# Attention with two-part projections: projections joined in twos on halves of the array, weighings in pairs, orders from a table of places

**Profiler page.** How to read it: one execution, slowest core, us unless ns; L and a number is a source line. 1 busy time by engine, 2 the same in 40 slices (tenths; PEclk the granted TensorE clock), 3 DMA queues, 4 the chain that set the end, 5 groups by cost and what they waited for, 6 DMA issues and landing times.

```text
span 302.4 us, 4278 instructions
## 1 busy us (share of the span) xinstructions
PE 272.4 (90%) x1579; PEld 130.0 (43%) x1579; DVE 197.7 (65%) x227; ACT 176.2 (58%) x214; POOL 157.9 (52%) x143
## 2 busy tenths in 40 slices
PE   8999397598979999999899999999999988899973
PEld 6447244233534444444444454446444433344422
DVE  6485355556777677887577668785876778864113
ACT  3224034456667768676448677674667666655760
POOL 3933639998199999993003069960000399900000
PEclk9999687989999999999999999999999999999999
DMA  7717839739773934399318933695159500101002
GB/s 240 214 44 217 192 53 121 175 61 120 138 245 52 125 37 152 98 117 173 126 69 109 109 83 122 96 121 171 54 86 121 90 2 4 33 3 69 1 0 72
DMA packets 16020, 31.11 MB, mean 103 GB/s; under 512 B 2232, under 2 KB 8248, under 8 KB 14656
## 3 DMA queue, kind: packets, MB, share of 16 engines
...
q10 hardware_dynamic: 832, 0.69, 0.8%
...
## 4 chain that ended last, share of the span: by engine, by line
PE 59%; DVE 18%; DMA 13%; issue 4%; SPq 2%; POOL 1%; ACT 1%; DVEq 0%; ACTq 0%; POOLq 0%
PE o_ps L1018 15%; DVE maxima L660 14%; PE job_ps L794 12%; PE pair_ps L990 11%; PE pair_ps L1003 9%; DMA stack<-qk_scratch 6%; PE job_ps L908 4%; DMA stack<-max_rows 3%; DVE qk_lo L676 2%; DMA w_raw<-wqkvT 2%; DMA qk_scratch<-qk_lo 2%; SPq L313 1%; PE pair_ps L882 1%; PE job_ps L849 1%; PE pair_ps L794 1%
## 5 line engine op out<-in xcount | busy, mean ns | idle before, releaser
L660 DVE TENSOR_REDUCE maxima<-pair_ps 128x2 f32<-128x1024 f32 x128 | 155.5, 1222 | 69.1 <-PE pair_ps L990 69.1
L513 ACT ACTIVATE probs<-pair_ps 128x1024 f32<-128x1024 f32 x128 | 130.8, 1025 | 65.6 <-PE pair_ps L1003 64.9
L990 PE MATMUL pair_ps<-stack 48*128 48x512 f32 x256 | 64.5, 500 | 8.2 <-DMA stack<-qk_scratch 7.6
L1018 PE MATMUL o_ps<-probs,vals 128*32 128x512 f32 x512 | 69.0, 612 | 0.8 <-ACT probs L513 0.8
L1003 PE MATMUL pair_ps<-stack 49*128 49x512 f32 x256 | 57.1, 444 | 9.8 <-DVE maxima L660 7.0
L990 PEld LDWEIGHTS pair_ps<-stack 48*128 48x128 f32 x256 | 24.2, 186 | 56.9 <-issue 40.0
L389 POOL TENSOR_TENSOR vals<-v_new,row 128x256 f32<-128x256 f32 x16 | 11.3, 733 | 48.5 <-ACT v_new L545 48.2
L1003 PEld LDWEIGHTS pair_ps<-stack 49*128 49x128 f32 x256 | 24.4, 187 | 28.3 <-DVE maxima L660 18.8
L488 POOL TENSOR_TENSOR prod<-amap,x_tok 128x1024 f32<-128x1024 f32 x12 | 28.6, 2382 | 0.9
L372 POOL TENSOR_TENSOR x_lo<-x_raw,x_hi 128x1024 fp32r<-128x1024 f32 x3 | 7.1, 2375 | 32.9 <-ACT x_hi L519 32.8
L490 POOL TENSOR_TENSOR y<-y,prod 128x1024 f32<-128x1024 f32 x8 | 19.1, 2382 | 0.6
...
## 6 DMA issues: line engine op xcount, KB each, us to landing
...
x_tok<-x SPq DMA_DIRECT2D x4, 512.0 KB, 14.3
...
```

Source lines behind the costliest of these rows:

```text
L513: nc.scalar.activation(probs[:, t % 4, :, :], ps[:, :, :], ACT.Exp, scale=SCALE).then_inc(exp_done, 1)
L660: nc.vector.tensor_reduce(maxima[:, gg % 2, :, pair, i], pair_ps[SLOT["S", u]][:, :, :], AX_X, ALU.max, negate=True).then_inc(s_reduced, 1)
L990: ins = nc.tensor.matmul(pair_ps[SLOT["S", u]][:, a, :], stack[64 * a:64 * a + ROWS, 0, p, i * P:(i + 1) * P], stack[64 * a:64 * a + ROWS, ...
L1018: ins = nc.tensor.matmul(o_ps[h * VW:(h + 1) * VW, :], vals[:, j, gg % G * HG + h, :], probs[:, (2 * k + h // 2) % 4, h % 2, :], start=(j ...
```

**Old kernel.**

| | us |
|---|---|
| median of 3 runs | 307.48 |
| lowest, highest | 306.29, 308.24 |
| span of the profiled execution, first to last instruction | 302.4 |
| busy in that span: PE, DVE, ACT, POOL | 272.4, 197.7, 176.2, 157.9 |
| granted PE clock, mean of the span | 0.977 |

**Reference program.**

```python
qkv = x @ Wqkv.T + bqkv                      # (4, 512, 3*256), heads of 16
attn = softmax(q @ k.T / sqrt(16))           # (4, 16, 512, 512)
coh = sigmoid(tanh(concat(x, c) @ Wc1.T + bc1) @ Wc2.T + bc2)
mod = attn * coh;  mod = mod / (mod.sum(-1) + 1e-8)
fp = layernorm(relu(c @ We1.T + be1) @ We2.T + be2)
fa = softmax(fp @ sin_table.T)               # one row per batch
mod = 0.79 * mod + 0.21 * fa
x = x + (mod @ v) @ Wout.T + bout
x = x + hamilton(q_left, hamilton(ifft(fft(x) * gate).real, conj(q_right)))
```

**Patch.**

- q0 with k0, q1 with k1, v0 with v1, coh0 with coh1 are done as twos in batches 1 to 3 (`project_two`). Each matmul of 128 rows is cut into two of 64. In phase A the first job works on rows 0 to 63 and the second on rows 64 to 127, in phase B the other way round; both phases add to the same bank. The first job has `o_ps`, the second `job_ps`. Phase A waits for the copies of all head groups weighed so far; the first W behind a two waits until the first job has been read out. In batch 0 the projections stay as they were.
- Every S, T, W and job has a place, a number on the scale of steps; PE, DVE and ACT each sort by it, DVE with lags for some jobs. W come in pairs between an S and a T.
- `probs` has six buffers instead of four; the exponential waits accordingly. The direct weights and `dir_part` lie in the last two of them.
- In the last batch the early output part stands behind tok3.

The core of the diff:

```diff
-JOB_STEPS = {"max0": 9, "max1": 17, "max2": 25, "max3": 33, "coh0": 2, "coh1": 6, "z": 7, "v1": 10, "zt": 11,
...
+RING = 6
+FIRST_AT = {'k0': -2.319,
+ 'dq1': -7.6,
...
+TWO_AT = {('q0', 'k0'): (-17.6, -17.5),
+ ('q1', 'k1'): (-9.365, -8.1),
...
+WEIGH_LAG = [3.55, 1.76]
+DVE_LAG = {'q0': 1.3, 'k0': 2.5, 'q1': 0, 'k1': 0, 'out': 0}
+ON_O = ("q0", "q1", "v0", "coh0")
+def places():
+    table = [(n, "S", n) for n in range(STEPS)] + [(n + LEAD + 0.5, "T", n) for n in range(STEPS)]
+    alone = (STEPS - LEAD) // 2
+    table += [(2 * k + LEAD + 1.5 + (WEIGH_LAG[k % len(WEIGH_LAG)] if k < alone - 2 else ALONE_LAG), "W", k)
+              for k in range(STEPS // 2)]
...
+PE_PLAN = [(kind, what) for _, kind, what in PLACES if kind != "X"]
+DVE_PLAN = [(kind, what) for _, kind, what in sorted(PLACES, key=lambda p: p[0] + lag_of(p[1], p[2], DVE_LAG))]
...
-        probs = sb("probs", [P, 4, 2, S])
+        probs = sb("probs", [P, RING, 2, S])
+        dir_part = probs[:, RING - 2].bitcast(F32R)
+        w_dir = probs[:, RING - 1]
...
-                    wait(act, av_done, t // 2 - 1)
+                    wait(act, av_done, t // 2 - RING // 2 + 1)
...
+            def project_two(two, phase):
+                jobs = [(two[0], two[2]), (two[1], two[2])]
+                b = two[2]
+                if phase == 0:
+                    for job in jobs:
+                        claim(job)
+                    wait(pe, o_raw_done, groups_weighed(two))
+                    pe.wait_ge(x_lo_done, b + 1)
+                    pe.wait_ge(w_split, 6)
+                else:
+                    pe.wait_ge(half_filled, 2 * twos_before(two) + 2)
+                for tile in range(2 if two[0] == "v0" else 1):
+                    for n, (k, a, c) in enumerate(((0, 0, 0), (1, 0, 0), (0, 1, 0), (1, 1, 0), (0, 0, 1), (1, 0, 1))):
+                        for second, job in enumerate(jobs):
+                            r = slice(64 * (second ^ phase), 64 * (second ^ phase) + 64)
...
+                                ins = nc.tensor.matmul(bank(job), w[a][r, k, c0:c0 + P], xs[c][r, b % 2, k, :], **edge)
+                            if n == 3 * KT - 1 and (tile == 1 or job[0][0] != "v"):
+                                ins.then_inc(job_filled if phase else half_filled, 1)
...
+                    if two_before_group(gg):
+                        first, _, b = two_before_group(gg)
+                        pe.wait_ge(*read_out((first, b)))
```

More of the change, by code:

```diff
@@ L44 @@
-LAST_STEPS = {"tok3": 46, "back1": 47, "out0": 48, "out1": 49}
+AT = {'max0': 9.2,
+ 'z': 10.9,
+ 'max1': 17.2,
+ 'zt': 18.664,
+ 'max2': 25.4,
+ 'field': 29.4,
+ 'max3': 33.2,
+ 'tok0': 26.042,
+ 'tok1': 35.7,
+ 'tok2': 41.3,
+ 'back0': 44.2,
+ 'tok3': 49.4,
+ 'back1': 52.058,
+ 'out0': 60.4,
+ 'out1': 66.191}
+FIRST_AT = {'k0': -2.319,
+ 'dq1': -7.6,
+ 'dk1': -3.522,
+ 'q1': 4.085,
+ 'k1': 5.2,
+ 'v0': 1.7,
+ 'v1': 3.274,
+ 'cond': 3.518,
+ 'norms': 4.134,
+ 'coh0': 6.6,
+ 'max0': 7.963,
+ 'fpre': 4.926,
+ 'coh1': 9.092,
+ 'z': 11.7,
+ 'zt': 20.3,
+ 'fpair': 12.2,
+ 'flog': 27.7}
@@ L89 @@
+PLACE = {job: n for n, job in enumerate(ORDER)}
+EVENTS = [(kind, n) for kind, n in PE_PLAN if kind in "ST"]
 ALONE = len(EVENTS) - LEAD
```

173 lines of the change are left out of this document (91 added, 82 removed).

**Effect.** The kernel now needs 2.9% less time.

| | before | after |
|---|---|---|
| median, us | 306.88 (305.84 to 308.24, 4 runs) | 300.98 (297.58 to 302.86, 4 runs) |
| span of the profiled execution | 302.4 | 300.7 |
| ratio of times | | 0.9707, 95% interval 0.9622 to 0.9792 |

The changed kernel is faster, by about 3%; forecast were 293 us in a range of 283 to 303, so the time lies in the range, 8 us above the forecast.

The account below looks back on a forecast made before the run. Transfers bound the start, waits between engines the middle (PE nearest its limit), exponentials the tail; -5.9 - 1.7 - 3.6 - 3.3 + 0.7 - 0.5 = -14.3 on 302.4 gives 288.1, plus 5.1 gives 293 us, range 283 to 303.

Parts of the forecast that it names:

- S113 to S125: Last stretch without projections: 0.7 us slower, 21.7 against 21.05, because tok3 and max2 now stand beside a pair.
- rival 1: Only the start gains; evacuations behind phase B and DVE's starving behind pairs eat the twos' saving; 301.6 us, chance 0.17.
- A batch: Eight four-step cycles from S49, summed by starts of reductions: 60.8 against 64.43 us, a gain of 3.6.
- The start: Up to S16: earlier copy, row maxima and second stack read bring S16 from 57.72 to 51.8, a gain of 5.9 us.
- the 15.6 us: At the start, the time from issue of the second stack read to S16, taken as unchanged.
- Rival 2: The start gains nothing: the second read lands when the queue lets it, not by its issue; 299 us, chance 0.08.
- Half clock after S16: After PE idles 7 us before S16, 2 us of half-speed PE charged to the next cycle.
- The twos: Paired half-row projections: phases of 1.44 us, saving 0.7 us for each of 12 twos, 8.4 us of PE time.
- rivals 3 and 4: In all 24 phases, half-row matmuls run in turn (326 us, chance 0.04), or weight loads are not hidden (307, 0.05).
- rival 4: Weight loads of a half are not hidden: 6 x 0.10 us in each of 24 phases; 307 us, chance 0.05.
- The tail: After S125: W63 some 20.5 us after its reduction rather than 21.9, back1 late by 0.85; net gain 0.5 us.
- The 5.1 us around the span: The old median of 307.48 less the profiled span of 302.4, carried over to turn 288.1 into 293 us.

Follow-up runs that it names:

- tokens_late: The changed kernel with the next batch's x_tok load held until the maxima of that batch's first head group have landed; 292.68 us, ratio 0.9557.
- filler: The changed kernel with four throwaway score tiles on PE ahead of each of T48, T64, T80 and T96; 295.96 us, ratio 0.9664.
- before_late: The kernel before, with only the later x_tok load of tokens_late added; 307.11 us, ratio 1.0051.
- both: tokens_late with the max jobs also placed earlier around the pair of W, so the row maxima are sent sooner; 294.74 us, ratio 0.9542.
- first_max: The kernel before with only the first max job moved, from step 9 to step 7; 304.08 us, ratio 0.9867.
- warm: mixed with 18 throwaway score tiles on PE in the wait ahead of S16; 289.58 us, ratio 0.9425.
- mixed: tokens_late with q and k projected on whole rows, v and coh left as twos; 293.01 us, ratio 0.9551.
- late_single: tokens_late with every second pair of weighings undone, those W standing alone two steps apart; 295.79 us, ratio 0.9625.

**Why the prediction was right, and where it fell short.**

By stretches (differences of the starts of reductions and of the spans, against the kernel before; us):

| stretch | forecast | after | tokens_late |
|---|---|---|---|
| start to S16 | -5.9 | -4.05 | -4.55 |
| S16 to S49 | -1.7 | -0.87 | -1.03 |
| S49 to S81 | -3.6 | +0.95 | -1.93 |
| S81 to S113 | -3.3 | +0.52 | -2.61 |
| S113 to S125 | +0.7 | +2.70 | -0.13 |
| tail | -0.5 | -0.96 | -0.93 |
| sum | -14.3 | -1.7 | -11.2 |

So the 300.98 us are in the range by its width and not by the forecast's sum: rival 1, for which the range had been widened, stood at 301.6.

**The row maxima: the step that failed.** In "A batch" the cycles max0/tok2/z/back0 and q0/k0 stood at 7.1 and 8.9; the max jobs were costed at their time on PE, and what is queued ahead of the landing of their 8 KB was left out. The steps are not what took its cover away: from the sending of T56's rows to that of T64's are 15.00 us (149.69 to 164.69), before 15.21, and before, 4.23 us from sending to T64 were enough. What moved is the bulk. SP works in order, and the second half of `out` stands ahead of the read of the stack and waits for job out1, whose place went from step 62 to 66.2. Before:

```profile
159.87 2.66 SPq L313 DMA_DIRECT2D stack<-qk_scratch  x6
```

```profile
173.24 0.53 ACTq L558 DMA_DIRECT2D stack<-max_rows  x1
```

After, where the second of the two `out` goes out at 153.69:

```profile
140.49 13.59 SPq L390 DMA_DIRECT2D out<-y  x2
154.24 2.68 SPq L379 DMA_DIRECT2D stack<-qk_scratch  x6
```

The read leaves 4.55 us after T56's rows instead of 1.84, so T64's rows go out 10.45 us behind it instead of 13.37 and land with the last of the bulk (88 GB/s from 170 to 172, none from 172 to 174); before, the bulk was through by 176 (6 GB/s from there to 178), and T64 came at 177.47. At T96 it is the same (4.55 for 1.82, 10.41 for 13.41). This is read from the traces and the table of places; no run puts out1 or the read back, so it is not tested. In the kernel before, the row maxima cost 1.7 us in two waits (T48, T120).

The cycles are 8.57 and 11.61, 4.2 us over the forecast, and in the next batch 8.82 and 7.29 for 7.1 and 6.2, 2.8 over. Of the first, 1.66 is half clock and 1.27 waiting, as filler and tokens_late split it; the rest stays in tokens_late. Tokens_late takes 5.8 us off 298.5 (4.6 by the two ratios), and before_late shows that it is the change that opens this wait. Rival 1 had the effect right, a wait that eats the gain of the middle, and the wrong place: a transfer, not the evacuations. The Trainium skill, page "DMA: Bandwidth & Descriptors", section "Anatomy of one DMA — SWDGE (gpsimd) path", gives a transfer, on another path of issue, a fixed cost near 2 us and the rest by its bytes. The first rows of maxima agree (1.83 us), the 6.7 at T64 do not; queueing behind other transfers is no part of that sum.

**The cycles.** The other six of the eight lie within 0.75 us of the forecast, four of them within 0.2. Cycle 3 has the row maxima too (T48, T80), but they are the smaller part of its excess: T48 waits 0.19 here and not at all in both, where the cycle is 6.64 for 6.1. The plain cycle with a pair, forecast at 6.15, is 6.17 (S116 to S120).

**The start**, -5.9: -4.05 at the reduction of S16 (54.21 for 58.26). The mechanism and the 15.6 us were right. What is missing lies in this execution's first us: the sum has dk0 done at 10.3, here it lasts till 12.36, 2.83 us where dq1 behind it took 1.32, about the factor of PE's two clocks, though the trace has no granted clock that early (starts in PE's timeline, the third row opens q0):

```profile
9.53 2.99 PE L866 MATMUL o_ps<-x_raw,probs 128*128 128x512 f32 x4
12.36 1.88 PE L866 MATMUL pair_ps<-x_raw,probs 128*128 128x512 f32 x4
13.68 1.02 PE L854 MATMUL pair_ps<-x_hi,w_hi 128*128 128x512 f32 x2
```

In filler, the same program up to T48, dk0 takes 1.71 and S16's reduction starts at 52.46, 5.8 before the old one: there the term is met. Rival 2 (no gain) is out by the time of the second read; first_max shows that the earlier read alone gives 2.2.

**Half clock after S16**, charged at 2 us, costs 3.8: S16 to S49 is 61.04 in warm and 64.85 in mixed.

**The twos.** A phase of 1.44 us was measured as 1.48, so rivals 3 and 4 are out; what that is worth was not. PE is busy 4.5 us less from S49 to S81 in tokens_late than before, and the batch is 1.9 shorter. Undone there, PE is busy for 59.06 instead of 57.39 us from 118 to 180, yet the batch is only 0.39 longer, and by the cycles the twos of v and coh gain what those of q and k lose. So for q and k rival 1 holds by the cycles (both results come together at the end of phase B); in the time mixed does not show it. The Trainium skill, page "TensorE: Matmul & The Clock Gate", Part 3, section "The mechanism", lets weights load beside running matmuls only where the row groups differ, in its list of what overlaps, while the sentence on the reorder window excepts a load into the background weight buffer. The load at 111.49 on the rows of the product of 111.48, and a round each 0.24 us, disagree with the list; by the measurement rival 4 has no cause.

**Pairs.** They gain nothing in the batches (late_single is 0.6 faster in each). Its loss lies at the end, by the clock (24.82 for 20.92); but the changed kernel, mixed and warm, with all their pairs, lose 2.8 there as well. That pairs keep the clock up is not shown.

**S113 to S125**, +0.7: 23.75 against 21.05, +2.7. The excess is half clock without any transfer; the pair and the max job run at the lower clock:

```profile
257.85 0.79 PE L1090 MATMUL pair_ps<-stack 49*128 49x512 f32 x2 [0.40 <-DVE maxima L726]
...
259.00 3.64 PE L1107 MATMUL o_ps<-probs,vals 128*32 128x512 f32 x16
262.57 0.38 PE L936 MATMUL job_ps<-ident,maxima 128*16 128x128 f32 x1
```

In tokens_late, where it doesn't happen, the stretch is 20.92, less than forecast. It comes in some traces (also mixed and warm) and not in others of the same order there (filler, both), and may be part of the spread; why it comes stays open.

**The tail**, -0.5: -1.0 from S125's reduction to the end (31.17 for 32.13). W63 starts 20.5 us behind that reduction, as forecast (290.00 for 269.50). The output part behind tok3 makes back1 late by 0.46 (2.19 us after tok3, before 1.73), where 0.85 was charged:

```profile
290.00 1.07 PE L1107 MATMUL o_ps<-probs,vals 128*32 128x512 f32 x8
291.66 0.63 PE L953 MATMUL job_ps<-ident,o_raw 128*128 128x128 f32 x4 [0.59 <-ACT o_raw L654]
...
293.85 0.60 PE L961 MATMUL job_ps<-ident,o_tok 128*128 128x128 f32 x4
```

**The 5.1 us around the span.** That carry was wrong: 1.8 lie around the span after, and if as much did before, the profiled execution of before was 3.3 shorter than the median of 307.48. Without the row maxima the sum of -14.3 would have been too good as well: tokens_late is 11.2 below the span of before. The two errors, 3.3 and 3.1, cancel; that tokens_late meets 293 so well is luck.

Not tried: out1 back at its old step, or the read of the stack ahead of `out` on SP; a ring of four in the new order; and what makes cycle 8 last 9.2 us even in both, where T64 does not wait.
